# Blocks of 256 tokens instead of 128 in the last mixture-of-experts layer

## The chip, the core and the metric

The kernel runs on one core of a Trainium2 chip. Its engines are TensorE (PE in the profile; PEld is its weight load), VectorE (DVE), ScalarE (ACT), GpSimd (POOL) and SyncE (SP, which here only issues DMAs). The metric is the device time of one execution in microseconds (us); the figure of a kernel is the median of its runs. The span of a profile is a little shorter than the time of the same execution.

## The reference

Two transformer layers on 2048 tokens (4 batches of 512) of 128 channels, all in float32. Each of the four sublayers adds its result to `x`. The last one is the one that matters here, a mixture of 8 experts in which each token goes to one expert:

```python
x = x + _L1_ffn_ref(_layernorm(x, axis=-1), w_router, w1, b1, w2, b2)   # E = 8, H = 128, F = 512

def _L1_ffn_ref(x, w_router, w1, b1, w2, b2):
    logits = jnp.einsum('bsh,he->bse', x, w_router)
    probs = jax.nn.softmax(logits, axis=-1)
    sel = jnp.argmax(probs, axis=-1)
    wgt = jnp.take_along_axis(probs, sel[..., None], axis=-1)[..., 0]
    ...
    for e in range(n_experts):
        h = jax.nn.relu(xt @ w1[e] + b1[e])
        y = h @ w2[e] + b2[e]
        m = (sel_t == e).astype(xt.dtype) * wgt_t
        out = out + m[:, None] * y
```

The three sublayers before it are a 16-head attention with a strict causal mask, a mixture of 16 experts (top 4, gelu), and a 16-head attention that keeps a part of the keys.

## The kernel before

The kernel is one program of several stages that follow one another: `attention0`, `experts0`, `attention1`, `experts1`. In each stage every engine has its own instruction stream, written out in the order in which it runs, and the streams wait for each other on semaphores. Nothing reorders them.

`experts1` (line 1800 on) sorts the tokens by expert and then computes each block of tokens with the weights of one expert only.

- **Routing.** The tokens are normalised and turned, their 8 logits computed (L1942 to L1955), the best expert of each found (`dve_route`), and each token gets a row number in a table in DRAM, `sorted_x` (`dve_places`). The tokens of an expert take whole blocks of `BLK` rows, so the last block of each expert is partly empty. `LEVELS` constants in `steps_of` serve to count the full blocks of each expert, and `table` says which expert each block belongs to. A row of `sorted_x` is `W` = 258 floats: the token's 128 channels, its 128 normalised channels, its router weight and its number.
- **Scatter.** POOL sends the rows to their places with 16 indirect DMAs (L2172), 128 tokens each.
- **Number of blocks.** The program can't know how many tokens an expert gets, so it always runs the largest number of blocks that may be needed, `NBLK` (L1805). Before the change that is (2048 - 8) // 128 + 8 = 23 blocks of 128 rows, 2944 rows for 2048 tokens.
- **Blocks.** For each block SP loads the expert's weights (`sp_weights`, 514.5 KB, `WD` = 8 buffers, the first 8 loads go out as soon as `table` is there, each later one when the block 8 before it is done) and fetches the block's rows (`sp_fetch`, L2199, one DMA for each block, a buffer for each). PE turns the block's tokens (`pe_turn`, L1912, one transpose per 128 rows), multiplies by the first weights (`pe_first`, L1902, 4 matmuls) and by the second (`pe_second`, L1923, 4 matmuls), and turns the result back (`pe_back`, L1932). DVE copies the turned tokens out of PSUM (L2080) and adds the weighted result to `x` (L2087, one instruction per 128 rows, `OD` = 3 buffers). ACT does the relu (L2117, 4 per block) and the second bias (L2124). POOL puts the result to its rows of the output with indirect DMAs (L2151, one per 128 rows); a row that no token took holds a number out of bounds and is skipped.
- **Order on PE** (L1957 to L1965): in turn b first(b), turn(b+1), second(b-1), back(b-2).

So that empty rows are skipped, the whole of `sorted_x` is filled beforehand from a tile `blank`, with one DMA that SP issues in `experts0` (L1772), between that stage's own loads of router shares (`r_share`, L1761) and of expert weights (`r_w1s`, `r_w2s`, L1755 and L1756). POOL splits those weights into a high and a low part (L372, L374) for PE (L1547 is the first matmul that uses them); the scatter waits for the fill on the semaphore `vacant`.

A float32 matmul appears in the trace as two records, each with its weight load: the 4 matmuls of L1902 in a block are 8 records. `P` is 128, `G` = BLK // P is the number of 128-row groups of a block.

Of the kernel before, what the change touches and what calls it, by code (L numbers as in the profile page):

```python
# [23 lines left out]
P = 128  # L24
# [46 lines left out]
def build(nc, a, out):  # L71
    B, N, C = a["x"].shape
    NT = N // P
    T = B * NT
# [6 lines left out]
    E1 = a["w_all1"].shape[0]  # L81
    I1 = (a["w_all1"].shape[2] - 1) * P // (2 * P + 1)

    with ExitStack() as ctx:
# [3 lines left out]
        def sem(name):  # L88
            return ctx.enter_context(nc.semaphore(name))
# [46 lines left out]
        consts = sem("consts")  # L136
        passed = sem("passed")
        vacant = sem("vacant")
        SLOTS_L1 = ((T * P - E1) // P + E1) * P
        sorted_x = nc.dram_tensor("sorted_x", [SLOTS_L1, 2 * C + 2], F32)  # L140
        shares = nc.dram_tensor("shares", [T * P // 512, E0, 512], F32)
        blank = sb("blank", [P, 2 * C + 2])
# [1336 lines left out]
        def experts0(R):  # L1479
# [11 lines left out]
            with ExitStack() as at:  # L1491
# [271 lines left out]
                def sp_program(sp):  # L1763
# [6 lines left out]
                    for u in range(2):  # L1770
                        sp_share(sp, 0, u, DONE[u])
                    sp.dma_start(sorted_x[:, :].rearrange("(n p) w -> p n w", p=P),  # L1772
                                 blank[:].unsqueeze(1).to_broadcast([P, SLOTS_L1 // P, 2 * C + 2])).then_inc(vacant, 16)
                    with sp.Fori(1, E // 2 - 1) as t:
# [24 lines left out]

        def experts1():  # L1800
            E, I, NF = E1, I1, I1 // P
            BLK = P
            LEVELS = T * P // BLK
            G = BLK // P
            NBLK = (T * P - E) // BLK + E  # L1805
            CH = T * P // 512
# [9 lines left out]
            with ExitStack() as at:  # L1816
                def sbt(name, shape, dt=F32):
                    return at.enter_context(nc.sbuf_tensor(f"s_{name}", shape, dt))
# [34 lines left out]
                xg = sbt("xg", [P, NBLK, G, W])  # L1853
                x_t = sbt("x_t", [P, 2, BLK])
                hid = sbt("hid", [P, 2, NF, BLK])
                y = sbt("y", [P, 2, BLK])
                xo = sbt("xo", [P, OD, G, C])
# [364 lines left out]
        with ExitStack() as across:  # L2222
            R = Routing(across)
            attention0(R)
            experts0(R)
        attention1()
        experts1()


# [56 lines left out]
```

## Time and profile before

| what | value |
|---|---|
| median of 3 runs | 1055.11 us (1052.23, 1055.11, 1055.39) |
| the profiled execution: its own time | 1052.23 us |
| its span | 1050.5 us |
| PE busy | 907.2 us (86%) |
| DVE, ACT, POOL busy | 735.4, 645.3, 532.2 us |
| DMA moved | 47.72 MB |
| last PE instruction of the routing to the end of the span | 963 us to 1050.5 us |

The last line covers the scatter, the loop over blocks and the last transfers to the output. Busy time of PE is a sum of record lengths, and records of PE overlap: the next matmul starts before the one ahead of it is recorded as ended. How long a row of matmuls takes is therefore read from their starts.

### The profile page before, as it was taken

How to read it: one execution, taken by the hardware profiler on the slowest of the kernel's cores; microseconds unless marked ns; L12 is line 12 of the kernel's file. 1: busy time of each engine (PE TensorE's matmuls, PEld its weight loads, DVE VectorE, ACT ScalarE, POOL GpSimd, SP SyncE). 2: the span in 40 equal slices, each digit the busy share in tenths (PEclk: the TensorE clock that was granted, in tenths of full speed). 3: DMA queues.
4: the chain of work that ended last, by engine and by line, in shares of the span. 5: the costliest groups of instructions: out<-in, count | busy, mean ns of one | idle time of the engine just before them, and what ended most of it. 6: DMA issues, size and time to landing. Idle time of an engine off the chain costs nothing. (4 is left out here: it accounts for less than half of the span.)

```text
span 1050.5 us, 19121 instructions
## 1 busy us (share of the span) xinstructions
PE 907.2 (86%) x6022; PEld 597.2 (57%) x6022; DVE 735.4 (70%) x2088; ACT 645.3 (61%) x1435; POOL 532.2 (51%) x655
## 2 busy tenths in 40 slices
PE   2999898988789999977989899989999998974197
PEld 1444444433567888865656566657665655553197
DVE  4577777763677999985889778968896878435022
ACT  1366565643667888863767677777776766751065
POOL 4043636343033445300465876787678767950434
PEclk9999999996899999996999999999999979995599
DMA  5000000000173444500000000000000000000893
GB/s 172 0 2 1 1 1 22 1 23 1 42 230 103 131 119 108 125 7 1 2 1 2 2 1 2 2 1 2 1 2 2 1 2 1 2 1 11 287 285 120
DMA packets 31514, 47.72 MB, mean 45 GB/s; under 512 B 3804, under 2 KB 18673, under 8 KB 31424
## 3 DMA queue, kind: packets, MB, share of 16 engines
q1 hardware_dynamic: 29488, 43.42, 14.6%
q0 software_dynamic: 1504, 3.17, 0.8%
q8 instruction: 47, 0.77, 0.3%
q14 instruction: 43, 0.35, 0.1%
q10 hardware_dynamic: 432, 0.01, 0.0%
HBM read 40.25 MB, written 6.79 MB: 45 GB/s over the span
## 5 line engine op out<-in xcount | busy, mean ns | idle before, releaser
L1435 POOL TENSOR_SCALAR probs<-probs,rinv 128x128 f32<-128x128 f32 (+3 forms) x256 | 273.7, 1084 | 112.4 <-DVE rinv L1303 112.4
L1297 DVE CUSTOM_DVE_ANT_0 probs<-psum,adj 128x128 f32<-128x128 f32 (+3 forms) x256 | 122.0, 477 | 60.8 <-PE psum L1162 45.0
L1370 ACT ACTIVATE probs<-probs,rowmin 128x128 f32<-128x128 f32 (+3 forms) x256 | 141.7, 559 | 27.2 <-DVE rowmin L1297 26.0
L1379 ACT ACTIVATE pt<-psum 128x128 f32<-128x128 f32 (+3 forms) x256 | 98.5, 435 | 78.9 <-PE psum L1172 76.6
L789 ACT ACTIVATE pT<-psum 128x1024 f32<-128x1024 f32 (+3 forms) x128 | 89.8, 702 | 66.9 <-PE psum L583 65.8
L1162 PE MATMUL psum<-k_sb,q_sb 64*128 64x256 f32 (+3 forms) x512 | 112.6, 493 | 19.3 <-DVE rowmin L1297 18.6
L720 DVE TENSOR_REDUCE top<-psum 128x2 f32<-128x256 f32 (+3 forms) x128 | 102.7, 817 | 26.6 <-PE psum L571 26.3
L1286 DVE MAX8 top<-w 128x8 f32<-128x131 f32 (+3 forms) x208 | 103.1, 496 | 4.6
L1693 ACT ACTIVATE m_hid<-psum,b1t 128x512 f32<-128x512 f32 x128 | 84.6, 689 | 33.9 <-PE psum L1549 32.1
L1636 DVE TENSOR_TENSOR m_hid<-m_hid,r_share 128x1024 f32<-128x1024 f32 x64 | 85.5, 1336 | 25.4 <-ACT m_hid L1693 19.0
L1172 PEld LDWEIGHTS psum<-ident,probs 128*128 128x128 f32 x640 | 69.5, 143 | 59.2 <-POOL probs L1435 33.5
L1172 PE MATMUL psum<-ident,probs 128*128 128x128 f32 x640 | 101.1, 290 | 0.5 <-POOL probs L1435 0.5
L1188 PE MATMUL psum<-pt,v_sb 128*64 128x128 f32 x1280 | 100.6, 288 | 0.0
L1283 DVE MATCH_REPLACE8 w<-top,w 128x131 f32<-128x131 f32 (+3 forms) x208 | 99.8, 480 | 0.0
L844 POOL TENSOR_SCALAR_AFFINE_SELECT pT<-pT 128x512 f32<-128x512 f32 x64 | 40.8, 637 | 98.5 <-ACT pT L789 97.9
L1642 DVE TENSOR_TENSOR m_hid_lo<-m_hid,m_hid_hi 128x1024 fp32r<-128x1024 f32 x64 | 83.1, 1299 | 1.4 <-ACT m_hid_hi L1701 1.3
L1188 PEld LDWEIGHTS psum<-pt,v_sb 128*64 128x64 f32 x1280 | 68.9, 139 | 22.4 <-issue 22.1
L1162 PEld LDWEIGHTS psum<-k_sb,q_sb 64*128 64x128 f32 x512 | 43.3, 190 | 56.5 <-DVE rowmin L1297 30.6
L1701 ACT ACTIVATE m_hid_hi<-m_hid 128x1024 fp32r<-128x1024 f32 x64 | 67.3, 1052 | 8.2 <-DVE m_hid L1636 8.2
L571 PE MATMUL psum<-kst,q 32*128 32x128 f32 (+3 forms) x256 | 62.9, 436 | 0.0
L583 PE MATMUL psum<-q,kst 32*128 32x512 f32 (+3 forms) x256 | 55.4, 426 | 5.8 <-ACT pT L789 5.5
L595 PE MATMUL psum<-pT,v_aug 128*32 128x128 f32 (+3 forms) x512 | 52.4, 484 | 6.3 <-POOL pT L844 6.3
(281 smaller groups left out, 1853.0 us busy)
## 6 DMA issues: line engine op xcount, KB each, us to landing
r_share<-shares SPq DMA_DIRECT2D x14, 1024.0 KB, 7.4
s_wb<-in_w_all SPq DMA_DIRECT2D x23, 514.5 KB
sorted_x<-blank SPq DMA_DIRECT2D x1, 2967.0 KB, 18.4
s_xg<-sorted_x SPq DMA_DIRECT2D x23, 129.0 KB, 3.0
r_w1s<-in_w SPq DMA_DIRECT2D x16, 128.0 KB, 6.0
r_w2s<-in_w SPq DMA_DIRECT2D x16, 128.0 KB, 6.6
r_share<-shares SPq DMA_DIRECT2D x8, 256.0 KB, 3.7
x_tok<-in_x SPq DMA_DIRECT2D x4, 256.0 KB, 3.9
```

What stands on the lines that cost most here:

```text
L720: dve.tensor_reduce(top[:, U % 2, i, g:g + 2], psum[:, a % 4:a % 4 + 2, 0:K], AX.X, ALU.max).then_inc(reduced, 1)
L789: act.activation(pT[:, c % PR:c % PR + 2, 0:W], psum[:, 4:6, 0:W], ACT.Exp).then_inc(exped, 1)
L1162: pe.matmul(s_bank[h][:, 0:K], q_sb[rows, b % 2, p, i * P:K], k_sb[rows, b % 2, p, 0:K], start=True, stop=True).then_inc(scored, 1)
L1172: mm = pe.transpose(t_bank[h][:, kb * P:(kb + 1) * P], probs[:, (2 * n + h) % PR, kb * P:(kb + 1) * P], ident[:])
L1188: mm = pe.matmul(bank[64 * h:64 * h + 64, cols], v_sb[:, b % 2, kb, c:c + D1], pt[:, (2 * n + h) % 4, kb * P:(kb + 1) * P], start=(kb == 0 ...
L1283: dve.match_replace(out=w1[:, cols], in_to_replace=top[:, i, :], in_values=src[:, cols], imm_value=TAKEN).then_inc(ranked, 1)
L1286: dve.max(top[:, i, :], src[:, cols]).then_inc(ranked, 1)
L1297: dve.tensor_tensor_reduce(probs[:, k, 0:K], s_bank[h][:, 0:K], adj[:, OFF[i]:OFF[i] + K], 1.0, FLOOR, ALU.add, ALU.min, rowmin[:, k:k + 1 ...
L1370: act.activation(probs[:, k, 0:K], probs[:, k, 0:K], ACT.Exp, bias=rowmin[:, k:k + 1], scale=-1.0, accum_out=rsum[:, k:k + 1]).then_inc(ex ...
L1379: act.activation(pt[:, (2 * n + h) % 4, 0:K], t_bank[h][:, 0:K], ACT.Copy).then_inc(pt_ready, 1)
L1435: pool.tensor_scalar(probs[:, k, 0:K], probs[:, k, 0:K], rinv[:, k:k + 1], None, ALU.mult).then_inc(normed, 1)
L1636: dve.tensor_tensor(h, h, R.share[:, u, k, :].unsqueeze(1).to_broadcast([P, NF, 512]), ALU.mult).then_inc(scaled, 1)
```

## The change

`BLK` in `experts1` becomes 256, and the size of `sorted_x` follows it. Everything else in the stage is computed from `BLK`: `G` becomes 2, `LEVELS` 8 instead of 16, and `NBLK` becomes (2048 - 8) // 256 + 8 = 15 blocks, 3840 rows instead of 2944.

```diff
-        SLOTS_L1 = ((T * P - E1) // P + E1) * P
+        SLOTS_L1 = ((T * P - E1) // 256 + E1) * 256
@@
         def experts1():
             E, I, NF = E1, I1, I1 // P
-            BLK = P
+            BLK = 256
             LEVELS = T * P // BLK
             G = BLK // P
             NBLK = (T * P - E) // BLK + E
```

On PE, in the middle of the loop over blocks, this stood in a row before, for one turn of the loop and the start of the next (`s_x_t` are the turned tokens, `s_wb` the weights, `s_hid` the hidden values, `s_xg` the fetched rows, `s_y` the result):

```order
L1902 MATMUL psum<-s_x_t,s_wb 128x128 x4
L1912 MATMUL psum<-ident,s_xg 128x128
L1923 MATMUL psum<-s_hid,s_wb 128x128 x4
L1932 MATMUL psum<-ident,s_y 128x128
L1902 MATMUL psum<-s_x_t,s_wb 128x128 x4
```

and this stands there now:

```order
L1902 MATMUL psum<-s_x_t,s_wb 128x256 x4
L1912 MATMUL psum<-ident,s_xg 128x128 x2
L1923 MATMUL psum<-s_hid,s_wb 128x256 x4
L1932 MATMUL psum<-ident,s_y 128x128 x2
L1902 MATMUL psum<-s_x_t,s_wb 128x256 x4
```

The order of the four steps is the same. Each matmul has 256 columns instead of 128, each pair of steps that transposes has two transposes instead of one, and there are 15 turns instead of 23.

On POOL, the whole stage, from the constants to the last put:

```order
-L2157 MEMSET s_steps_of 128x1 x16
-L2158 IOTA s_blk_no 128x23
+L2157 MEMSET s_steps_of 128x1 x8
+L2158 IOTA s_blk_no 128x15
 L2161 COPY s_pay<-s_ids 128x16
 L2164 COPY s_pay<-x_tok 128x4x128 x4
-L2172 DMA sorted_x<-s_pay,s_dest 2944x258 x16
-L2151 DMA out_x<-s_xo,s_xg 2048x128 x23
+L2172 DMA sorted_x<-s_pay,s_dest 3840x258 x16
+L2151 DMA out_x<-s_xo,s_xg 2048x128 x30
```

The scatter keeps its 16 DMAs; the puts become 30, two after each block. On SP the fill of `sorted_x` in `experts0` stands where it stood, with 30 groups of 128 rows instead of 23:

```order
 L1769 DMA m_comb_e<-shares 16x4x512
 L1761 DMA r_share<-shares 128x4x512 x2
-L1772 DMA sorted_x<-blank 128x23x258
+L1772 DMA sorted_x<-blank 128x30x258
 L1774 UNCONDITIONAL_BRANCH
```

In `experts1` SP issues 15 loads of weights instead of 23 and 15 fetches of 256 rows instead of 23 of 128.

## Rows read from the trace of the kernel before

**Rows 1.** Busy time by stretch: stretch, length, engines (records), PE clock, DMA share, GB/s
```profile
992.40:999.70 7.30, 6.28 (x26) 5.64 (x27) 0.87 (x3) 2.50 (x8) 0.00 (x0) 0.50 0.84 227
1001.00:1040.00 39.00, 39.00 (x352) 38.99 (x351) 12.07 (x39) 28.71 (x99) 18.13 (x19) 1.00 0.77 252
```

**Rows 2.** Chain that ended last, from the first fetch on: start us, length us, what
```profile
990.47 1.96 DMA s_xg<-sorted_x
992.47 0.49 PE psum L1912
...
993.42 2.05 PE psum L1902 x8
...
996.16 2.05 PE psum L1902 x8
...
1004.22 0.89 PE psum L1902 x8
1005.11 0.11 PE psum L1912
1005.22 0.89 PE psum L1923 x8
1006.11 0.11 PE psum L1932
```

**Rows 3.** Waits from 990 to 1050 us: who, for whom, total us, times, longest
```profile
PE psum L1902 <- DVE s_x_t L2080: 0.9, 2, 0.5
...
PE psum L1932 <- DVE s_xo L2087: 0.5, 1, 0.5
```

**Rows 4.** Groups from 930 us on, by shape: count, busy us, mean ns, idle before
```profile
L2117 ACT ACTIVATE s_hid<-psum,s_wb 128x128 f32<-128x128 f32 x92 | 26.4, 368 | 44.5 <-PE psum L1902 43.6 <-issue 0.7
...
L2151 POOL DMA_INDIRECT out_x<-s_xo,s_xg x23 | 22.6, 982 | 35.7 <-DVE s_xo L2087 28.7 <-issue 7.0
...
L2080 DVE COPY s_x_t<-psum 128x128 f32<-128x128 f32 x23 | 6.7, 289 | 39.1 <-PE psum L1912 36.9 <-PE psum L1902 1.2 <-issue 0.9
```

**Rows 5.** Matmuls of attention1 in order of time: start us, length to the last end
```profile
676.71 0.60 PE L1137 MATMUL psum<-relu,strict 128*128 128x256 f32 x2
677.14 0.82 PE L1140 MATMUL psum<-relu,ones 128*128 128x128 f32 x4
```

**Rows 6.** The same view of experts0, matmuls of 512 columns
```profile
318.80 0.40 PE L1561 MATMUL psum<-m_hid_hi,r_w_hi 128*128 128x512 f32 x1
319.04 0.40 PE L1563 MATMUL psum<-m_hid_hi,r_w_lo 128*128 128x512 f32 x1
```

**Rows 7.** Groups of the whole trace by shape, 128 against 256 columns
```profile
L1140 PE MATMUL psum<-relu,ones 128*128 128x256 f32 x16 | 4.8, 380 | 0.0
L1140 PE MATMUL psum<-relu,ones 128*128 128x128 f32 x24 | 4.6, 274 | 0.0
...
L1251 DVE SCALAR_TENSOR_TENSOR w<-psum,causal 128x256 f32<-128x256 f32 x4 | 1.7, 414 | 0.0
...
L1251 DVE SCALAR_TENSOR_TENSOR w<-psum,causal 128x128 f32<-128x128 f32 x4 | 1.1, 280 | 0.0
```

**Rows 8.** The end of the loop in order of time, second(22) and the last puts
```profile
1042.10 1.06 PE L1923 MATMUL psum<-s_hid,s_wb 128*128 128x128 f32 x8
...
1042.30 0.35 DVE L2087 SCALAR_TENSOR_TENSOR s_xo<-psum,s_xg 128x128 f32<-128x128 f32 x1 [1.02 <-PE psum L1932]
...
1043.44 0.98 POOL L2151 DMA_INDIRECT out_x<-s_xo,s_xg  x1 [0.40 <-issue]
...
1044.73 0.98 POOL L2151 DMA_INDIRECT out_x<-s_xo,s_xg  x1 [0.30 <-issue]
1046.02 0.98 POOL L2151 DMA_INDIRECT out_x<-s_xo,s_xg  x1 [0.30 <-issue]
```

**Rows 9.** DMA issues of the page: KB, median us to landing
```profile
sorted_x<-blank SPq DMA_DIRECT2D x1, 2967.0 KB, 18.4
```

**Rows 10.** The stage of the fill in order of time: SP, POOL, PE
```profile
303.07 6.93 SPq L1755 DMA_DIRECT2D r_w1s<-in_w  x1
...
317.84 0.60 POOL L372 CAST r_w_hi<-r_w1s 128x256 fp32r<-128x256 f32 x1 [6.28 <-DMA r_w2s<-in_w]
318.53 0.74 POOL L374 TENSOR_TENSOR r_w_lo<-r_w1s,r_w_hi 128x256 fp32r<-128x256 f32 x1
...
328.27 0.40 PE L1547 MATMUL psum<-r_xt_hi,r_w_hi 128*128 128x512 f32 x1
```

## The prediction

> **What bounds the kernel now.** I read three views. First the busy time by stretch: the edit touches one stage, so I cut out its stretches. From 1001 to 1040 us PE is busy all 39.00 us at full clock (2.4 GHz), while DVE is busy for 12.07, ACT for 28.71 and POOL for 18.13; just before, from 992.4 to 999.7 us, PE runs at half clock (1.2 GHz), after the long idle time of the scatter [rows 1]. Then the chain of waits: in the loop it holds PE alone, one block being 0.89 (first), 0.11 (turn), 0.89 (second), 0.11 (back), that is 2.00 us [rows 2]. Last the waits: in the whole loop PE waits for DVE only, 0.9 us twice at the start and 0.5 us once at the end; it never waits for weights, fetches or ACT [rows 3]. So the loop is paid in PE streaming, and what counts is how many columns PE streams. At the end POOL takes over: the last three puts stand 1.29 us apart [rows 8].
>
> **What the change does to that.** Rows computed rise from 23 x 128 = 2944 to 15 x 256 = 3840, by 30%; weight loads fall from 23 to 15. The kernel pays PE columns and never waited for weights, so it gains nothing and pays for the padding. The parts:
>
> **Price of a group of 4 matmuls with 256 columns.** Before, 8 records in 0.89 us, 0.111 each. Two records of 128x256 float32 at full clock start at 676.71 and the next matmul at 677.14, so 0.215 each [rows 5]. Per 128 columns a record of L1140 grows from 274 to 380 ns, 106 ns [rows 7]; 111.5 + 106.5 = 218 ns agrees within the rounding. Bounds: 0.213 (only the 106.5 of each 128 columns) and 0.24, the distance of matmuls that stream as long with other types [rows 6]. I take 0.218, so first and second are 1.75 us each; the transposes double to 0.22 each. A block: 2 x 1.75 + 2 x 0.22 = 3.94 us, against 2.00.
>
> The record length misleads here: 380/274 is 1.39, the starts say 1.96. The Trainium skill, "TensorE: Matmul & The Clock Gate", section "Single matmul latency", adds a constant of 398 cycles to the columns, (398 + N)/2.4; taken with N = 512 it makes 379 ns, and the trace agrees with its 380.
>
> **Cover in the loop.** ACT: a relu took 368 ns [rows 4]; I put 256 columns at about 0.5 us (DVE's like step grows from 280 to 414 ns, [rows 7]); 5 x 0.5 = 2.5 us, beside PE's 3.94. DVE: a copy of 289 + 134 = 0.42 us and two sums of 0.35: 1.1 us. POOL: 2 puts x 1.29 = 2.6 us [rows 4, 8]. All stay under 3.94, so they cost nothing within the loop; if PE were under 2.6 us a block, POOL would be the bound. Weights: 514.5 KB now have 3.94 us instead of 2.00; the fetches go out all at once and land far ahead.
>
> **Before the loop.** The two counting steps on DVE work on 64 instead of 128 elements: -0.15 us. Scatter: the same 16 DMAs. First fetch: 258 KB instead of 129 KB, which took 1.96 us [rows 2]. Bounds 0 and +1.96 (twice the whole); at the 227 GB/s of the stretch [rows 1] 129 KB more are 0.57 us; I take +0.5. So turn(0) starts 0.35 us later, at 992.82.
>
> The Trainium skill, "DMA: Bandwidth & Descriptors", section "Anatomy of one DMA — SWDGE (gpsimd) path", puts about 2.0 us of a DMA as fixed and the rest at bytes/436e9; by that the term would be +0.3 us, and the 1.96 us of the first fetch is as short as its fixed part.
>
> **The slow part.** Before, first(0) starts 993.42, 0.95 us after the turn. Now one more transpose at half clock (about 0.21) and a copy longer by 0.13: first(0) at 993.42 + 0.35 + 0.34 = 994.1. At half clock 8 records took 2.05 us; 128 more columns each at twice 106.5 ns are 8 x 0.213 = 1.7: 3.75 us. From its end to the next first there were 996.16 - 995.47 = 0.69 us; with transpose and copy 1.03, so first(1) starts 998.9. If the clock returns at 999.7 as before, 0.8 us of its 3.55 us of starts are done, 77% remain at full clock: 1.37, ends 1001.05. Then turn(2) 0.22, second(0) 1.75: first(2) starts 1003.0.
>
> **The steady part.** From first(2) to the start of second(14): 13 firsts, 13 seconds, 12 turns, 13 backs = 26 x 1.75 + 25 x 0.22 = 51.0 us. second(14) starts at 1054.0. Before, second(22) started at 1042.10 [rows 8]: +11.9 us.
>
> **The tail.** Before: from second(22) at 1042.10, the sum of block 20 started 0.20 later and took 0.35, its put followed 0.79 later at 1043.44, then two more at 1.29 us, the last at 1046.02; from there 0.98 and 3.5 us to the end of the span, 8.4 us in all. Now: 0.20 + 2 x 0.35 + 0.79 = 1.69 us to the first put of block 12, and six puts, since three blocks are open and each has two: 5 x 1.29 = 6.45. The last starts 8.14 us after second(14) (block 14's sum is ready about 4.1 us after it, so POOL sets this), end 8.14 + 0.98 + 3.5 = 12.6 us. Tail: +4.2 us.
>
> **The fill.** 3.0 MB took 18.4 us [rows 9]; 30/23 of it is 24.0, +5.6. SP stood 6.93 us at the next issue, `r_w1s`, because of it, and POOL's split of those weights began at 317.84 and ended at 319.27; PE needs them at 328.27 [rows 10]. Slack 9.0 us, of which 5.6 are used: cost 0. If the cover is gone, each microsecond beyond costs one, plus the half clock after an idle PE.
>
> **Sum.** 11.9 + 4.2 = +16.1 us. Span 1050.5 + 16.1 = 1066.6; with the 1.7 us around the span, 1068.3. The profiled execution was the fastest of three; on the median of 1055.11 the same sum gives 1071.2. I predict 1069.8, between them.
>
> **Rivals.**
> Price by instruction, not by column (the faster side). If a pass cost the same at 256 columns as at 128, 0.111 us, a block would be 2 x 0.89 + 0.44 = 2.2 us and POOL's 2.6 would bind: 30 puts x 1.29 = 38.7 us from about 1004.0, then 3.2 us more than the last start's slot: end near 1045.9, -4.6 us, 1047.6. If it grew like the record length, 1.39 times, a group would be 1.24 us: 26 x 0.51 = 13.3 us less, and 1.5 less in the slow part: +1.3, no change. For it: half as many instructions per row, and that view of mean durations. Against it: the starts in [rows 5]. It decides from a distance of 0.147 us down (16.1 us over 228 records). Chance 4 in 100, half for each.
> The Trainium skill has a rule of this kind, same page, section "Back-to-back issue gap": in a stream of weight loads and matmuls about 81 ns at N = 128 and 131 ns at N = 512. With 512 cycles a pass that would make 8 x 0.131 = 1.05 us a group and a faster kernel; the trace does not agree, it has 0.24 us between matmuls of 512 columns [rows 6].
> The clock returns later. PE's start is shifted and has a longer gap between first(0) and first(1). If first(1) and second(0) run wholly at half clock: 3.55 - 2.17 and 3.55 - 1.75, +3.2 us, 1073. For it: a full clock needed some 7 us of work before. Chance 12 in 100.
> The fill comes out from its cover, because SP or the transfers take longer than in proportion: 3 to 6 us, 1071 to 1075. Against: 3.4 us of slack are left. Chance 5 in 100.
> Weights were the bound after all, and 8 fewer loads (4.1 MB) give time back: no row of waits supports it; what it could give is below 1 us. Chance 3 in 100, counted half as no change.
> That fewer blocks would run than 15 is excluded: their number is fixed in the program.
>
> **Numbers.** Forecast 76 in 100, the rest as said. A measurement of this kernel tells 0.3% (3.2 us) from no change. Faster 3 in 100, same 4, slower 93. The range: 1068.3 or 1071.2 by the base, -1.1 to +4 for the distance of records (0.213 to 0.24), -0.5 to +1.5 for the fetch, up to +3.2 for the clock; these seldom come together, so 1064.5 to 1075.
>
> **What would show it.** Right: in the chain 8 records of L1902 in about 1.75 us, blocks 3.9 us apart, PE busy throughout at full clock, no wait for weights; second(14) starting near 1054; six puts of POOL 1.29 us apart at the end; the fill landing in about 24 us and PE without a wait near 328 us. Wrong: groups well under 1.5 us; PE waiting for DVE, for a put or for a fetch in the loop; a stop in experts0 after the fill; a half clock inside the loop.

## The result and the profile after

The changed kernel takes 1069.38 us (median of 4 runs, 1066.71 to 1071.12), the kernel before 1054.11 us (median of 4, one more than shown ahead). The ratio is 1.0162 with a 95% interval of 1.0121 to 1.0202: slower, by 13 to 21 us. The forecast was 1069.8, range 1064.5 to 1075.0. The profiled execution took 1069.63 us, its span is 1067.9 us.

In the views below the columns are those of the rows shown ahead of the prediction. Busy time by stretch, changed kernel:

```profile
992.40:1000.00 7.60, 6.30 (x16) 4.47 (x17) 0.85 (x2) 1.68 (x4) 0.00 (x0) 0.50 1.04 339
...
1004.00:1052.00 48.00, 48.00 (x247) 41.72 (x246) 12.40 (x36) 25.85 (x61) 21.64 (x22) 1.00 0.32 100
```

PE is busy without a gap again in the loop, at full clock, and only for longer [rows 1]. The memory has calmed down: a DMA share of 0.32 instead of 0.77. That brought nothing, since PE had not waited for it. The chain of waits of the changed kernel, from the first fetch to the first whole turn of the loop:

```profile
989.67 2.76 DMA s_xg<-sorted_x
...
992.48 0.70 PE psum L1912 x2
...
993.78 3.75 PE psum L1902 x8
...
998.56 3.75 PE psum L1902 x8
...
1002.74 1.83 PE psum L1923 x8
1004.57 1.73 PE psum L1902 x8
1006.29 0.22 PE psum L1912 x2
1006.51 1.73 PE psum L1923 x8
1008.24 0.22 PE psum L1932 x2
```

(A piece of the chain begins where the piece before it ended: the first(2) that stands here at 1004.57 starts at 1004.40 in the order of time.) A block of 256 rows is 1.73 + 0.22 + 1.73 + 0.22 = 3.90 us, where two blocks of 128 were 4.0 [rows 2]. Per row the loop is 2.5% cheaper, and it computes 30% more rows. The end of the changed kernel in order of time:

```profile
1054.82 1.89 PE L1923 MATMUL psum<-s_hid,s_wb 128*128 128x256 f32 x8
...
1056.42 0.98 POOL L2151 DMA_INDIRECT out_x<-s_xo,s_xg  x1 [1.40 <-DVE s_xo L2087]
...
1057.71 0.98 POOL L2151 DMA_INDIRECT out_x<-s_xo,s_xg  x1 [0.30 <-DVE s_xo L2087]
...
1058.99 0.98 POOL L2151 DMA_INDIRECT out_x<-s_xo,s_xg  x1 [0.30 <-DVE s_xo L2087]
1060.28 0.98 POOL L2151 DMA_INDIRECT out_x<-s_xo,s_xg  x1 [0.30 <-issue]
1061.57 0.98 POOL L2151 DMA_INDIRECT out_x<-s_xo,s_xg  x1 [0.30 <-issue]
1062.86 0.98 POOL L2151 DMA_INDIRECT out_x<-s_xo,s_xg  x1 [0.30 <-issue]
```

Six puts stand 1.29 us apart behind second(14), where three stood behind second(22) [rows 8].

**A ruler for one stage.** Executions of one and the same kernel differ by several us (the kernel before ran from 1046.37 to 1059.16 in 17 runs taken beside the first experiments), and most of it arises ahead of the stage that was changed. So I compare traces from the end of the last step of the routing, the DVE instruction that writes `s_dest`, to the end of the span. That instruction in the kernel before and in the changed one:

```profile
967.41 0.18 DVE L2066 CAST s_dest<-s_destf 128x16 uint32<-128x16 f32 x1
```

```profile
966.60 0.17 DVE L2066 CAST s_dest<-s_destf 128x16 uint32<-128x16 f32 x1
```

| from the end of `s_dest` | before | changed | difference |
|---|---|---|---|
| to the start of first(2) | 32.3 | 37.6 | +5.3 |
| first(2) to the start of second(22) or second(14) | 42.2 | 50.4 | +8.2 |
| from there to the end of the span | 8.4 | 13.1 | +4.7 |
| together | 82.9 | 101.1 | +18.2 |

(First(2) starts at 999.92 and at 1004.40, second(22) at 1042.10, second(14) at 1054.82.) The whole spans differ by 17.4 us, as the changed kernel came to the stage 0.8 us earlier. The runs alone bound the difference at 13 to 21 us; how it is shared out among the parts of the stage is read from one execution of each kernel.

### The profile page after: what moved, and what is told of

Read it like the earlier page. It is cut to its first block and busy times, and to the rows that moved or that the text cites. A ratio compares the mean times of both kernels' runs of the same rounds, so it can differ in the third digit from the quotient of the medians.

```text
span 1067.9 us, 18738 instructions
## 1 busy us (share of the span) xinstructions
PE 912.8 (85%) x5908; PEld 598.8 (56%) x5908; DVE 736.7 (69%) x2087; ACT 642.8 (60%) x1395; POOL 538.5 (50%) x654
## 5 line engine op out<-in xcount | busy, mean ns | idle before, releaser
L1162 PE MATMUL psum<-k_sb,q_sb 64*128 64x256 f32 (+3 forms) x512 | 109.9, 482 | 23.5 <-DVE rowmin L1297 23.0
L1636 DVE TENSOR_TENSOR m_hid<-m_hid,r_share 128x1024 f32<-128x1024 f32 x64 | 86.3, 1348 | 25.6 <-ACT m_hid L1693 18.2
L1172 PE MATMUL psum<-ident,probs 128*128 128x128 f32 x640 | 98.6, 285 | 0.7 <-POOL probs L1435 0.7
L1188 PE MATMUL psum<-pt,v_sb 128*64 128x128 f32 x1280 | 98.4, 284 | 0.0
L844 POOL TENSOR_SCALAR_AFFINE_SELECT pT<-pT 128x512 f32<-128x512 f32 x64 | 40.7, 637 | 98.2 <-ACT pT L789 97.7
L1561 PE MATMUL psum<-m_hid_hi,r_w_hi 128*128 128x512 f32 x128 | 51.2, 400 | 8.6 <-DVE m_hid_lo L1642 8.6
## 6 DMA issues: line engine op xcount, KB each, us to landing
sorted_x<-blank SPq DMA_DIRECT2D x1, 3870.0 KB, 24.7
```

Of the source, the lines that this page charges most:

```text
L1162: pe.matmul(s_bank[h][:, 0:K], q_sb[rows, b % 2, p, i * P:K], k_sb[rows, b % 2, p, 0:K], start=True, stop=True).then_inc(scored, 1)
L1172: mm = pe.transpose(t_bank[h][:, kb * P:(kb + 1) * P], probs[:, (2 * n + h) % PR, kb * P:(kb + 1) * P], ident[:])
L1188: mm = pe.matmul(bank[64 * h:64 * h + 64, cols], v_sb[:, b % 2, kb, c:c + D1], pt[:, (2 * n + h) % 4, kb * P:(kb + 1) * P], start=(kb == 0 ...
L1636: dve.tensor_tensor(h, h, R.share[:, u, k, :].unsqueeze(1).to_broadcast([P, NF, 512]), ALU.mult).then_inc(scaled, 1)
```

## The experiments

All are compared with the kernel before by their runs, and with both kernels by the ruler above, which comes from one profiled execution each. Where two kernels have the same loop, the ruler mostly repeats within 0.3 us: 82.9 and 83.2 (fill30), 101.1, 101.0 (fill46) and 100.9 (wide_after). wide_before is the exception: its loop is that of the kernel before, and it reads 84.4. With 128-row blocks and 3 result buffers, then, differences of some 1.5 us may be chance.

| kernel | from `s_dest` to the end, us | median, us | ratio to before, interval |
|---|---|---|---|
| before | 82.9 | | |
| changed | 101.1 | 1069.38 | 1.0162 (1.0121 to 1.0202) |
| fill30 | 83.2 | 1052.99 | 1.0002 (0.9973 to 1.0031) |
| blocks30 | 100.1 | 1072.95 | 1.0170 (1.0120 to 1.0221) |
| blocks30_od8 | 97.6 | 1069.62 | 1.0150 (1.0093 to 1.0208) |
| split | 102.7 | 1073.42 | 1.0197 (1.0154 to 1.0240) |
| tail1 | 97.7 | 1068.32 | 1.0152 (1.0112 to 1.0191) |
| fill46 | 101.0 | 1080.45 | 1.0279 (1.0228 to 1.0331) |
| warm_after | 107.1 | 1078.31 | 1.0233 (1.0191 to 1.0275) |
| wide_after | 100.9 | 1071.03 | 1.0177 (1.0138 to 1.0215) |
| wide31_after | 96.8 | 1067.96 | 1.0133 (1.0088 to 1.0179) |
| wide_before | 84.4 | 1055.16 | 1.0006 (0.9972 to 1.0041) |
| wide31_before | 81.1 | 1055.10 | 1.0007 (0.9968 to 1.0045) |
| wide31_od8 | 79.8 | 1053.24 | 0.9981 (0.9953 to 1.0009) |

The medians of before beside these were 1052.05, 1053.08, 1053.05 and 1054.13 in the four batches.

### The longer fill alone (fill30)

```diff
-        SLOTS_L1 = ((T * P - E1) // P + E1) * P
+        SLOTS_L1 = 30 * P
```

> The kernel before with only the sorted table made as large as in the changed kernel (3840 rows instead of 2944): blocks of 128, 23 of them, as before. Theory (padding is paid in matmul columns, the longer fill stays under its cover): the fill lands in about 24.7 us instead of 18.4, PE's matmuls of the next expert wait for nothing, no difference in time (within 2 us). Rival (the longer fill costs part of the 15 us): 3 us or more above the kernel before, with a stop of PE near 329 us.

The ratio is 1.0002, and the ruler says 83.2 against 82.9: the longer fill costs nothing. How little was left of its cover is seen in the order of time of this kernel, POOL and then PE:

```profile
325.58 1.49 POOL L372 CAST r_w_hi<-r_w1s 128x256 fp32r<-128x256 f32 x1 [13.20 <-DMA r_w2s<-in_w]
327.14 0.74 POOL L374 TENSOR_TENSOR r_w_lo<-r_w1s,r_w_hi 128x256 fp32r<-128x256 f32 x1
```

```profile
328.88 0.40 PE L1547 MATMUL psum<-r_xt_hi,r_w_hi 128*128 128x512 f32 x1
```

The split ends at 327.88, PE needs it at 328.88: 1.0 us of cover, where there were 9.0 [rows 10].

### A fill half as long again (fill46)

The changed kernel with 46 groups of 128 rows in the table.

```diff
-        SLOTS_L1 = ((T * P - E1) // 256 + E1) * 256
+        SLOTS_L1 = ((T * P - E1) // 256 + E1) * 256 + 16 * P
```

> The changed kernel with a table of 46 groups of 128 rows instead of 30 (5888 rows, the 16 extra groups unused), so that only the fill in the first mixture of experts gets longer, from 24.7 to about 38 us. Theory (about 1 us of cover is left at 30 groups): POOL's split of the next expert's weights ends about 13 us later, near 340, PE stops near 329 for some 11 to 12 us, and the kernel is 11 to 14 us slower than the changed one. Rival (PE's need comes much later, or the loads overtake the fill): under 4 us.

1080.45 us, 11 above the changed kernel; the stage at the end is the same (101.0). The cover ends where it was foreseen, at the first matmul of that expert. From the order of time of this kernel, SP's issue, then PE:

```profile
306.36 20.75 SPq L1755 DMA_DIRECT2D r_w1s<-in_w  x1
```

```profile
338.15 0.80 PE L1547 MATMUL psum<-r_xt_hi,r_w_hi 128*128 128x512 f32 x1 [5.86 <-POOL r_w_lo L374]
```

The stop was 5.86 us, half of what was expected: the fill landed after 34.1 instead of 38 us, and this execution came to PE's need 3.5 us later than the changed kernel did. The matmul after the stop ran at half clock (0.80 instead of 0.40 us). `s_dest` came 11.1 us later than in the changed kernel, and the traces share that out: 3.5 us were there before the stop (3.3 of them already at SP's transfer L363, at 268.18 instead of 264.93 us, ahead of the fill), 5.9 are the stop, and 1.7 come between the stop and `s_dest`, most of it from the first seven matmuls, which ran at half clock. So the longer fill cost 7.6 us in this execution; why the median lies 11 us above is open. That a longer fill comes out from its cover is shown, its price per microsecond isn't.

### The same rows in blocks of 128 (blocks30, blocks30_od8)

```diff
-        SLOTS_L1 = ((T * P - E1) // P + E1) * P
+        SLOTS_L1 = 30 * P
@@
-            NBLK = (T * P - E) // BLK + E
+            NBLK = 30
```

> Blocks of 128 rows as before, but 30 of them, so that 3840 rows are computed as in the changed kernel; the seven more blocks are empty. Theory (the rows computed set the time, not the size of a block): 7 blocks more at 2.00 us are +14.0 us, the tail as before (three puts 1.29 us apart), so about 14 us above the kernel before and 1 to 3 us below the changed kernel. Rival (large blocks cost by themselves, through a longer slow start, a longer first fetch, a longer tail): clearly under 10 us above before. Rival (weight loads or puts bind when there are more blocks): over 18 us, with PE waiting in the loop.

The ruler gives 100.1, 17.2 above before, where 14.0 was expected; the changed kernel has 101.1. So the rows computed explain most of the time. But 3.2 us were not explained. The waits of blocks30 in its last stage (who, for whom, total us, times, longest):

```profile
DVE s_xo L2087 <- DMA out_x<-s_xo,s_xg: 16.2, 12, 3.8
...
PE psum L1932 <- DVE s_xo L2087: 2.5, 3, 1.7
```

A sum waits until the put of three blocks before has landed, and the transpose back waits for the sum. Two puts stand in its chain of waits:

```profile
1019.84 7.87 DMA out_x<-s_xo,s_xg
...
1028.95 5.32 DMA out_x<-s_xo,s_xg
```

The next kernel has 8 result buffers:

```diff
-            OD = 3
+            OD = 8
```

> The kernel with 30 blocks of 128 rows, with 8 instead of 3 result buffers (OD), so that a sum waits for a put of eight blocks before. The 30 blocks took 17.2 us more than the kernel before from s_dest to the end, where 7 blocks of 2.00 us make 14.0. Theory (the rest is late landings of puts, on which sums and then PE waited): no wait of sums for puts, PE without a stop in the loop, 14 to 14.5 us more than the kernel before, that is about 97 us from s_dest to the end. Rival (the rest is the slow start or the tail): still about 100 us.

97.6 us, 14.7 above before, PE waits for DVE in the loop only at its start (0.9 us) and end (0.5 us), and no sum waits for a put. So late landings of puts were 2.5 of the 3.2 us. The 0.7 that are left are nearly all in the tail, 9.0 us instead of 8.4 (see the tail below). The kernel before had such waits too (11.4 us in 11 waits of DVE), within PE's cover in the execution that was profiled. The changed kernel has none: a put of its loop landed after 2.1 to 3.6 us, beside 103 GB/s (1010 to 1050 us) where blocks30 had 277. That the traffic is what delays the puts is an inference; no run changed the traffic alone. This is the one thing that large blocks gave, and against the profiled execution of the kernel before it was worth nothing. The medians of blocks30_od8 and of the changed kernel, 1069.62 and 1069.38, don't show the 3.5 us between them.

### Columns or instructions (split)

The changed kernel with each matmul cut in two. In `pe_first`:

```diff
-                        mm = pe.matmul(h_bank[2 * (b % 2) + f // 2][:, half], wb[:, b % WD, cols], x_t[:, b % 2, :],
-                                       start=True, stop=True)
+                        for g in range(G):
+                            part = slice(f % 2 * BLK + g * P, f % 2 * BLK + (g + 1) * P)
+                            mm = pe.matmul(h_bank[2 * (b % 2) + f // 2][:, part], wb[:, b % WD, cols],
+                                           x_t[:, b % 2, g * P:(g + 1) * P], start=True, stop=True)
```

and in `pe_second` a loop over g outside that over f in the same way.

> The changed kernel with each matmul of 256 columns cut into two of 128: the same columns in 16 records per group instead of 8. Theory (columns are paid, an instruction costs little): per group 16 x 0.1116 = 1.79 us instead of 1.73, 30 groups: +1.5 to +2 us. Rival (a fixed price per instruction or weight load counts): 16 records cost over 2.0 us a group, +8 us or more.

From its chain of waits:

```profile
1012.36 1.79 PE psum L1904 x16
1014.15 0.22 PE psum L1914 x2
1014.37 1.79 PE psum L1927 x16
```

1.79 instead of 1.73 us a group, as worked out; the ruler says +1.6. Eight more instructions with eight more weight loads cost 0.06 us, and 16 records of 128 columns take nearly what 8 of 256 take: columns are what is paid.

### The six puts at the end (tail1)

One put instead of two after each of the last three blocks; the other 128 rows of those blocks are left out.

```diff
-                    for g in range(G):
+                    for g in range(G if b < NBLK - OD else 1):
@@
-                        sp.wait_ge(put[k], 16 * G * uses)
+                        sp.wait_ge(put[k], 16 * G * uses - 16)
```

> The changed kernel with one put instead of two after each of the last three blocks (the second 128 rows of these blocks are not written to the output). Theory (POOL's six puts in a row set the end): three puts less at 1.29 us; block 14's sum is ready about 4 us after the start of second(14), its put about 0.8 later, so the last put starts near 4.9 us after second(14) instead of 8.0: about 3.1 us shorter after second(14), the loop unchanged. Rival (the end waits for something else, a landing or the last sum): less than 1 us shorter.

Its end in order of time (PE, then POOL):

```profile
1055.31 1.89 PE L1923 MATMUL psum<-s_hid,s_wb 128*128 128x256 f32 x8
```

```profile
1056.91 0.98 POOL L2151 DMA_INDIRECT out_x<-s_xo,s_xg  x1 [1.40 <-DVE s_xo L2087]
1058.86 0.98 POOL L2151 DMA_INDIRECT out_x<-s_xo,s_xg  x1 [0.96 <-DVE s_xo L2087]
1060.14 0.98 POOL L2151 DMA_INDIRECT out_x<-s_xo,s_xg  x1 [0.30 <-issue]
```

The last put starts 4.83 us after second(14) (expected 4.9), instead of 8.04, and the ruler says 97.7 instead of 101.1, -3.4, of which 3.2 are that start. POOL's six puts set the end. The medians, 1068.32 and 1069.38, can't tell these 3 us apart.

### The slow start (warm_after, wide_after, wide31_after)

In the changed kernel, work for PE while it waits for the scatter, into a PSUM bank that nothing else uses then:

```diff
+                    for _ in range(108):
+                        pe.matmul(banks[2][:, 0:P], ident[:], ident[:], start=True, stop=True)
                     pe_turn(pe, 0)
```

> The changed kernel with 108 matmuls of 128 columns on the identity, into an unused PSUM bank, while PE waits for the scatter and the first fetch. Theory (the first turns and firsts run at half clock only because PE stood idle): the groups of first(0) and first(1) take 1.9 instead of 3.75 us, their transposes half, so the loop ends about 4.2 us earlier at an unchanged start; the steady blocks stay at 3.90 us. Rival (the slow first groups come from fetches and weights that share the memory): first(0) still takes over 3 us. If the extra matmuls run past the first fetch, the start moves later by what is left of them.

The kernel became 9 us slower, and yet its first groups are short. From its order of time:

```profile
992.99 12.51 PE L1957 MATMUL psum<-ident 128*128 128x128 f32 x86 [1.03 <-issue]
1005.34 0.38 PE L1912 MATMUL psum<-ident,s_xg 128*128 128x128 f32 x2
1006.33 1.96 PE L1902 MATMUL psum<-s_x_t,s_wb 128*128 128x256 f32 x8 [0.61 <-DVE s_x_t L2082]
```

Between 979 and 993 us PE stood still ten times, 8.2 us in all, for nothing that the profile shows as a releaser ("issue"), while weights and scatter moved 304 GB/s (381 from 975 to 985 us). PE's last 86 extra records began at 992.99 and took until 1005.5, while SP began to issue the fetches at 992.1 and they landed after 2.8 to 6.6 us: the loop waited for the extra work. The same work in few instructions:

```diff
+                    for _ in range(26):
+                        pe.matmul(banks[2], ident[:], rneg[:], start=True, stop=True)
                     pe_turn(pe, 0)
```

> The changed kernel with 26 matmuls of 512 columns (instead of 108 of 128) while PE waits for the scatter and the first fetch. Theory (what made the first try slow was the number of instructions: PE ran out of them while the transfers filled the memory, and had 86 records left when the first fetch landed): 52 records run in one stretch, end before the fetch lands, first(0) starts at once and at full clock in 1.9 us; from the last step of the routing (s_dest) to the end 4 to 4.5 us less than in the changed kernel, 1065 to 1066 us. Rival (any work of PE in that stretch disturbs the scatter or the weights): the first fetch lands over 1 us later after s_dest, no gain.

```profile
969.26 23.72 PE L1957 MATMUL psum<-rneg,ident 128*128 128x512 f32 x52
999.15 0.69 PE L1912 MATMUL psum<-ident,s_xg 128*128 128x128 f32 x2 [6.16 <-DMA s_xg<-sorted_x]
1000.45 3.75 PE L1902 MATMUL psum<-s_x_t,s_wb 128*128 128x256 f32 x8 [0.61 <-DVE s_x_t L2082]
```

Half a result: the 52 records, with about as many columns as the 216, ran in one stretch, though the DMAs moved 395 GB/s in its last 10 us. So the number of instructions was what hurt the first try. But they ended 6.16 us too early, and first(0) ran at half clock as ever, without a gain. The same 26 matmuls in the kernel before:

> The kernel before, blocks of 128, with the same 26 matmuls of 512 columns ahead of the loop. Theory: first(0), first(1) and most of second(0) at full clock, 1.0 us less for each of the first two and 0.8 for the third, transposes and gaps 0.3: about 3 us less from s_dest to the end, 0.3% faster than before. Rival (put landings or POOL bind as soon as PE starts earlier): less than 1 us.

They gave no gain either, for the same reason: PE stood idle for 5.58 us before the first fetch and ran first(0) at half clock. The ruler says 84.4, 1.5 more than before. First(2) comes as early as before (32.4 us after `s_dest`); 1.4 us are lost in the loop, which is that of the kernel before. Sums wait for puts for 14.7 us in it, some of its turns take 2.3 to 2.6 us instead of 2.00, and a put stands in its chain of waits:

```profile
1033.08 6.43 DMA out_x<-s_xo,s_xg
```

The cover under which such waits cost the kernel before nothing is thin.

With 31 in the changed kernel:

> The changed kernel with 31 instead of 26 matmuls of 512 columns ahead of the loop. The 26 took 23.7 us and ended 6.2 us before the first fetch landed, and the clock had fallen again. 31 take about 28.2 us of some 29.5. Theory (the clock stays up over a gap of about 1 to 2 us): first(0) and first(1) in 1.9 instead of 3.75 us, from s_dest to the end about 97 us instead of 101.1. Rival (the slow first groups are not the clock of an engine that stood idle): first(0) still over 3 us, 101 us from s_dest to the end.

```profile
963.58 28.23 PE L1957 MATMUL psum<-rneg,ident 128*128 128x512 f32 x62
993.70 0.44 PE L1912 MATMUL psum<-ident,s_xg 128*128 128x128 f32 x2 [1.88 <-DMA s_xg<-sorted_x]
994.74 1.97 PE L1902 MATMUL psum<-s_x_t,s_wb 128*128 128x256 f32 x8 [0.61 <-DVE s_x_t L2082]
```

Idle for 1.88 us instead of 6.16, PE kept its full clock; first(0) took 1.97 instead of 3.75 us, with the same fetches and weights in flight (321 GB/s from 992 to 1000 us, 339 in the changed kernel). 96.8 us by the ruler, 4.3 less. So the slow start was the clock. The medians, 1067.96 and 1069.38, can't tell the 4.3 us.

### A faster kernel out of it? (wide31_before, wide31_od8)

> The kernel before with the same 31 matmuls. Theory: first(0), first(1) and second(0) at full clock: from s_dest to the end about 80 us instead of 82.9, 3 us faster than the kernel before. Rival (with 128-row blocks the landing of the puts binds once PE is early, as in the 30-block kernel): less than 1 us gained, PE waiting for sums that wait for puts.

81.1 instead of 82.9 us. First(2) comes 3.0 us earlier after `s_dest`, and 1.2 of it are lost again; sums wait for puts for 12.8 us, and some of PE's turns take 2.16 to 2.43 us. That this comes from the earlier start isn't shown, as wide_before lost 1.4 us in its loop without one. The medians, 1055.10 and 1053.05, show no gain. With 31 matmuls and OD = 8:

> The kernel before, blocks of 128, with the 31 matmuls of 512 columns ahead of the loop and 8 instead of 3 result buffers. With 3 buffers the loop began 3.0 us earlier after s_dest, but only 1.8 us were left at the end (81.1 instead of 82.9). Theory (the other 1.2 us went to sums and then PE waiting for puts that landed late): no wait of sums for puts, all blocks 2.00 us, 79.9 us from s_dest to the end, a time 0.3% under the kernel before. Rival (the 1.2 us are lost at the tail or to code and transfers, not to puts): still about 81 us.

79.8 us by the ruler, as worked out, and not one wait of a sum for a put. Its waits for PE in the whole loop:

```profile
PE psum L1902 <- DVE s_x_t L2082: 1.0, 2, 0.5
...
PE psum L1932 <- DVE s_xo L2089: 0.5, 1, 0.5
```

So the stage is 3.1 us shorter than before. The runs give 1053.24 against 1054.13, ratio 0.9981 with an interval of 0.9953 to 1.0009: 0.3% would fit, no change as well. That the stage is shorter is read from one execution; that the kernel is faster isn't shown.

## Why the prediction was right or wrong

**Cause and size.** The time and the direction were as forecast, and the cause as well: PE pays for the rows it computes. blocks30_od8 has the rows without the larger block and takes 14.7 of the 18.2 us of the ruler. The other 3.5 us, which only the ruler shows, are a balance against blocks30_od8: the changed kernel reaches first(2) 5.0 us later after `s_dest` (37.6 against 32.6), its tail is 4.1 us longer (13.1 against 9.0), and its steady part is 5.6 us shorter (50.4 against 56.0), since it has fewer columns left there and cheaper ones. The prediction had all three terms, the slow start and the tail too small.

**Price of a group.** 1.75 us was forecast, 1.73 measured, that is 0.216 for each record. The Trainium skill, "TensorE: Matmul & The Clock Gate", section "Back-to-back issue gap", gives N/2.4 + 2.5 ns for a lone matmul; with the 512 cycles of such a record that is 215.8 ns, and this trace agrees. Its figure for streams, 131 ns at N = 512, on which the rival from the page stood, does not hold here. split adds that a record more costs some 7 ns. The steady part came out at 50.4 instead of 51.0 us. (In the range, 0.24 instead of 0.218 for a record is 26 x 8 x 0.022 = 4.6 us, not 4.)

**The first fetch.** +0.5 us was forecast, +0.80 measured (2.76 instead of 1.96). The +0.3 us that the prediction worked out from the Trainium skill, "DMA: Bandwidth & Descriptors", section "Anatomy of one DMA — SWDGE (gpsimd) path", is further off; that section is on DMAs issued by GpSimd, and this fetch is issued by SP.

**The clock.** This step failed. I let the clock return at 999.7 us because it had done so before, and gave its later return 12 in 100. (In the kernel before it returned near 1000.15: 999.7 was only the end of the stretch in [rows 1].) It returned in second(0), near 1002.8: first(1) took 3.75 us whole. First(2) started at 1004.40 instead of 1003.0, on top of a stage that began 0.8 us earlier. Counted from `s_dest` the slow part was +5.3 us instead of the +3.2 that the sum implies (3.1 up to first(2), and 0.15 for the counting steps, which lie ahead of `s_dest`); 0.3 of the 2.1 us more are the fetch, 1.7 the clock. The rival had the price (+3.2 for both groups wholly at half clock, of which second(0) was only a part here). wide31_after shows that 4.3 us of the changed kernel hang on this clock.

It was no accident of one execution. In the five traces with 128-row blocks in which PE came out of the long wait at 1.2 GHz (before, fill30, blocks30, blocks30_od8, wide_before), 2.4 GHz returned 7.3 to 7.7 us after turn(0) started; in the five with 256-row blocks (changed, tail1, fill46, split, wide_after) 10.1 to 10.6 us after. So the moment moves with the block, and a moment read from a trace of small blocks can't be carried over to large ones. What in the larger block moves it stays open; one difference is PE's wait for the copy ahead of each of the first two groups, 0.61 instead of 0.47 us.

**The tail.** +4.2 forecast, +4.7 measured: POOL's six puts as worked out (the last 8.04 us after second(14), forecast 8.14), and then 5.04 instead of 4.48 us from the last put's start to the end of the span, which I had held constant. That stretch goes with the number of puts, not with the size of a block: 4.42 to 4.48 us in the five traces with 23 puts, 4.76 in tail1 with 27, 5.01 to 5.08 in the eight with 30, be their blocks 128 or 256 rows, that is about 0.08 us for each put more. What runs in it the views don't show.

**The fill.** Its cost of nothing was right, fill30 shows it. The cover was not. In the changed kernel:

```profile
sorted_x<-blank SPq DMA_DIRECT2D x1, 3870.0 KB, 24.7
```

```profile
324.68 1.17 POOL L372 CAST r_w_hi<-r_w1s 128x256 fp32r<-128x256 f32 x1 [12.35 <-DMA r_w2s<-in_w]
325.92 1.60 POOL L374 TENSOR_TENSOR r_w_lo<-r_w1s,r_w_hi 128x256 fp32r<-128x256 f32 x1
...
328.80 0.40 PE L1547 MATMUL psum<-r_xt_hi,r_w_hi 128*128 128x512 f32 x1
```

The fill took 24.7 us (24.0 forecast), but the split ended at 327.52, with 1.3 us of cover instead of the 3.4 I had counted. I moved only the landing; the weights behind the fill landed 6.8 us later rather than 5.6, and POOL took 2.8 us for the split instead of 1.4. One could call the 5 in 100 for this rival too low.

**Rivals.** The price by instruction is out (split, and 1.73 us a group). The weights as the bound are out: a third less of them changed no wait of PE for them, and blocks30_od8, with 30 loads and 284 GB/s, has none either. What did bind in blocks30 was the landing of puts; I had named the landing of puts only as something to look for.

**The offset.** The parts by the ruler come to 18.2 us, forecast 16.2 in the same parts; that the total still hit rests partly on chance: the changed kernel's profiled execution came to the stage 0.8 us early, and I had added a microsecond or two for the base. The measured ratio of 1.0162 is 17.1 us on 1054.11.

## What to carry to other kernels

Where PE streams without a gap, a larger tile is only worth what it saves per column; count the columns, padding included, before the instructions and the loads. The rows of a worst-case number of blocks grow with the block: here 15 x 256 rows for 2048 tokens instead of 23 x 128. And a large block is paid again at both ends: the first blocks run while the clock is low, and the last blocks' results leave in one queue.

## What the runs showed of the hardware

- An engine with nothing to compute can keep its clock up with idle work, but in many small instructions that work can itself come to a stop: 216 records of 128 columns left PE standing still for 8.2 us in 14 us while DMAs moved 304 GB/s, 52 records of 512 columns in the same place ran without a stop beside 395 GB/s. That instructions were fetched too slowly is my reading; the profile calls it "issue".
- After such work PE stood idle for 1.88 us and kept 2.4 GHz (wide31_after); after 6.16 us in one kernel and 5.58 in another it was at 1.2 GHz. In between, the length of the gap did not decide by itself: in `experts0` the changed kernel restarted at 1.2 GHz after 3.64 us without work, while fill46 restarted at 2.4 GHz after 3.95 us and the kernel before after 3.36 us, and both fell to 1.2 GHz within a microsecond, while they worked.
- A put of 128 rows can land 5 to 8 us after its issue when weights stream at the same time (7.87 and 5.32 us in blocks30, 6.43 in wide_before), enough to stop PE through three result buffers.
